# A graph network block: the recurrent cell with nodes on partitions instead of features

### What does this kernel compute?

```python
h   = relu(layernorm(x))                         # x: 64 graphs x 128 nodes x 128 features, float32
hc  = relu(bn1(conv1d(h^T, conv1_w)))            # 1 tap
x_conv = relu(bn2(conv1d(hc, conv2_w, pad=8)) + h^T)^T     # 17 taps
s   = h @ w_se.T + b_se                          # 3 columns
A   = exp(-(|s_n|^2 + |s_m|^2 - 2 s_n.s_m)) * adj
x_nmp = A @ relu(h @ w_msg.T + b_msg)
gi  = concat([x_conv, x_nmp]) @ w_ih.T + b_ih    # 256 -> 3 gates x 128
gh  = h @ w_hh.T + b_hh                          # 128 -> 3 gates x 128
r   = sigmoid(gi_r + gh_r)
z   = sigmoid(gi_z + gh_z)
n   = tanh(gi_n + r * gh_n)
out = x + (1 - z) * n + z * h
```

### What does the change do?

Nodes go onto the partitions for the whole cell. For each graph, 128 columns of h, nmp or conv (every fourth column, since the four graphs of a half are interleaved) are now the stationary side, and three weight matrices side by side, 384 columns, are the moving side. One graph has one PSUM bank: 128 columns for the input part of n, 256 for r and z, 128 for the hidden part of n. ScalarE writes the biases, broadcast over the partitions, into the bank before the products (`gate_seed`), and all products accumulate on them. A graph takes nine products of 384 columns. The gates are taken out in units of two graphs (the last pair's final two graphs are units of one). The transposes of the result are gone; in their place ScalarE computes h again with nodes on partitions (`h_nodes`), and VectorE makes the result from it and x in place. Two small bf16 matmuls per pair (`mark_written`) touch columns of a bank that nothing else had written. The bias loads, the order of operations on each engine and the buffers for nmp, rstd and norm_bias are adapted. Runs of removed lines that the listing above has are left out of the diff.

```diff
...
+        UNITS = [slice(0, 2), slice(2, 4), slice(4, 6), slice(6, 8)]
+        LAST_UNITS = UNITS[:3] + [slice(6, 7), slice(7, 8)]
+        def units(s):
+            return LAST_UNITS if s == NP - 1 else UNITS
+        def unit_count(s, u):
+            return len(UNITS) * s + u + 1
+        def before_unit(s, u):
+            return unit_count(s, u - 2) if u < 4 else unit_count(s, 1)
+        def slots(s, u):
+            first = units(s)[u].start % GB
+            return slice(first, first + units(s)[u].stop - units(s)[u].start)
...
+        def gate_bank(s, b):
+            if s == NP - 1 and b >= GB:
+                return (B_F0, B_F1, B_R, B_Z)[b - GB]
+            return (B_R, B_Z, B_HN, B_N)[b % GB]
+        def gate_cols(s, u, first, last):
+            graphs = units(s)[u]
+            b = gate_bank(s, graphs.start)
+            if graphs.stop - graphs.start == 1:
+                return bank[b][:, first:last].unsqueeze(1)
+            return banks[b // 2][:, :].rearrange("n (g c) -> n g c", g=2)[:, :, first:last]
...
+            def h_nodes(s, k):
+                if s == 0:
+                    act.wait_ge(w_lo_ready, splits_until("b"))
+                act.wait_ge(nbias_ready, s + 2 if s else k + 1)
+                if s > 0:
+                    act.wait_ge(y_ready, unit_count(s - 1, 2 * k + 1))
+                for b in range(k * GB, (k + 1) * GB):
+                    act.activation(h_rows[:, b, :], x_slots[s % 4][:, b, :], ACT.Relu, bias=norm_bias[s % 3][:, b:b + 1],
+                                   scale=rstd[s % 3][:, b:b + 1]).then_inc(nodes_ready, 1)
...
+            def gate_seed(s, b):
+                if s == 0 and b == 0:
+                    act.wait_ge(gate_bias_ready, 1)
+                if b >= GB and s == NP - 1:
+                    if b < GB + 2:
+                        act.wait_ge(nmplo_ready, 2 * s + 2)
+                    else:
+                        act.wait_ge(npre_ready, unit_count(s, 0))
+                elif b >= GB:
+                    act.wait_ge(npre_ready, unit_count(s, (b - GB) // 2))
+                elif s == 0:
+                    if b < 2:
+                        act.wait_ge(edge_ready, 2)
+                    else:
+                        act.wait_ge(nmplo_ready, b - 1)
+                else:
+                    act.wait_ge(npre_ready, unit_count(s - 1, 2 + b // 2))
+                    if s + 1 < NP and b < 2:
+                        act.wait_ge(edge_ready, 2 * (s + 1) + b + 1)
+                    if s + 1 < NP and b == 2:
+                        act.wait_ge(prime_done, s)
+                act.activation(bank[gate_bank(s, b)][:, :], gate_bias[:, :], ACT.Copy).then_inc(seed_ready, 1)
+            def gates_rz(s, u):
+                act.wait_ge(gru_done, unit_count(s, u))
+                wait(act, zn_ready, before_unit(s, u))
+                act.activation(t_rz[:, slots(s, u), :], gate_cols(s, u, RZ_COL, HN_COL), ACT.Tanh, scale=0.5
+                               ).then_inc(rz_ready, 1)
+            def gate_n(s, u):
+                act.wait_ge(npre_ready, unit_count(s, u))
+                act.activation(n_buf[:, slots(s, u), :], n_buf[:, slots(s, u), :], ACT.Tanh).then_inc(ngate_ready, 1)
...
-                    if s > 1:
-                        nmp_high(t, 0)
+                for b in range(GB):
+                    gate_seed(s, b)
+                if not ahead:
+                    gate_seed(s, GB)
+                    gate_seed(s, GB + 1)
+                h_nodes(s, 0)
+                h_nodes(s, 1)
                 conv_high(s, 0)
                 conv_high(s, 1)
                 if ahead:
-                    if s == 1:
-                        nmp_high(t, 0)
                     a1_high_sums(t)
                     a1_high_phases(t)
-                hh_n_half(s, 0)
+                if s + 2 < NP:
+                    x_normed(s + 2, 0)
+                gates_rz(s, 0)
+                gates_rz(s, 1)
+                if ahead:
+                    gate_seed(s, GB)
+                    gate_seed(s, GB + 1)
+                gate_n(s, 0)
+                if ahead:
+                    nmp_high(t, 0)
+                gate_seed(s, GB + 2)
+                gate_seed(s, GB + 3)
+                gate_n(s, 1)
                 if ahead:
                     nmp_high(t, 1)
-                gates(s)
+                if s + 2 < NP:
+                    x_normed(s + 2, 1)
+                gates_rz(s, 2)
+                gate_n(s, 2)
...
+            def n_hidden(s, u):
+                dve.wait_ge(rz_ready, unit_count(s, u))
+                wait(dve, y_ready, before_unit(s, u))
+                dve.scalar_tensor_tensor(n_buf[:, slots(s, u), :], t_rz[:, slots(s, u), 0:D], 1.0,
+                                         gate_cols(s, u, HN_COL, GC), ALU.add, ALU.mult).then_inc(hn_ready, 1)
+            def n_argument(s, u):
+                dve.wait_ge(hn_ready, unit_count(s, u))
+                hidden = n_buf[:, slots(s, u), :]
+                dve.scalar_tensor_tensor(hidden, hidden, 0.5, gate_cols(s, u, N_COL, N_COL + D), ALU.mult, ALU.add
+                                         ).then_inc(npre_ready, 1)
+            def n_gate_in(s, u):
+                n_hidden(s, u)
+                n_argument(s, u)
+            def z_times_h(s, u):
+                graphs = units(s)[u]
+                dve.wait_ge(rz_ready, unit_count(s, u))
+                dve.wait_ge(nodes_ready, PB * s + graphs.stop)
+                rows = h_rows[:, graphs, :]
+                dve.scalar_tensor_tensor(rows, t_rz[:, slots(s, u), D:2 * D], 1.0, rows, ALU.add, ALU.mult
+                                         ).then_inc(zh_ready, 1)
+            def add_x(s, u):
+                graphs = units(s)[u]
+                dve.wait_ge(zh_ready, unit_count(s, u))
+                rows = h_rows[:, graphs, :]
+                dve.scalar_tensor_tensor(rows, rows, 0.5, x_slots[s % 4][:, graphs, :], ALU.mult, ALU.add
+                                         ).then_inc(zx_ready, 1)
+            def z_side(s, u):
+                z_times_h(s, u)
+                add_x(s, u)
+            def z_times_n(s, u):
+                dve.wait_ge(ngate_ready, unit_count(s, u))
+                gate = n_buf[:, slots(s, u), :]
+                dve.scalar_tensor_tensor(gate, t_rz[:, slots(s, u), D:2 * D], 1.0, gate, ALU.subtract, ALU.mult
                                          ).then_inc(zn_ready, 1)
...
+            def result(s, u):
+                graphs = units(s)[u]
+                dve.wait_ge(zn_ready, unit_count(s, u))
+                dve.wait_ge(zx_ready, unit_count(s, u))
+                dve.scalar_tensor_tensor(x_slots[s % 4][:, graphs, :], n_buf[:, slots(s, u), :], -0.5, h_rows[:, graphs, :],
+                                         ALU.mult, ALU.add).then_inc(y_ready, 1)
+            def n_side(s, u):
+                z_times_n(s, u)
+                result(s, u)
...
             def gates(s):
...
+                n_gate_in(s, 0)
+                n_gate_in(s, 1)
+                z_side(s, 0)
+                z_side(s, 1)
...
+            def mark_written(t):
+                pe.wait_ge(msb_ready, 3 * t + 3)
+                first, last = (MSG_PARTS[2][1] - MSG_PARTS[2][0]) * MS, GC
+                middle = (first + last) // 2
+                for lo, hi in ((first, middle), (middle, last)):
+                    m = pe.matmul(bank[B_HN][:, lo:hi], ident_b[:, :], ident_b[:, 0:hi - lo], start=False, stop=True,
+                                  skip_group_check=True)
+                m.then_inc(prime_done, 1)
...
+            def gate_product(out, mat, hi, lo, b, stop, done=None):
+                high, low = by_graph(hi)[:, b], by_graph(lo)[:, b]
+                w_high, w_low = (w[:, mat:mat + 3, :].rearrange("i m o -> i (m o)") for w in (w_hi, w_lo))
+                pe.matmul(out, high, w_high, start=False, stop=False, skip_group_check=True)
+                pe.matmul(out, high, w_low, start=False, stop=False, skip_group_check=True)
+                final = pe.matmul(out, low, w_high, start=False, stop=stop, skip_group_check=True)
+                if done is not None:
+                    final.then_inc(done, 1)
+            def gru_hidden(s, graphs):
                 p = s % 2
...
                 for b in graphs:
-                    pe.matmul(bank[END_OUT_BANKS[1 + b]][:, 0:D], by_graph(z_h[1])[:, b], ident[:, :], start=True, stop=False)
-                pe.wait_ge(zn_ready, 2 * NP + i)
+                    k, at = b // GB, bank[gate_bank(s, b)]
+                    pe.wait_ge(seed_ready, PB * s + b + 1)
+                    gate_product(at[:, RZ_COL:GC], HH, h_hi[p][:, half(k)], h_lo[p][:, half(k)], b % GB, False)
+                    pe.wait_ge(nmplo_ready, 2 * s + k + 1)
+                    i = nmp_half(s, k)
+                    gate_product(at[:, N_COL:HN_COL], IH + 3, nmp_hi[i][:, :], nmp_lo[i][:, :], b % GB, False)
+            def gru_conv(s, graphs):
```

(148 more changed lines are left out.)

328 lines of the change are left out of this document (88 added, 240 removed).

### What does the profiler show before the change?

How to read it: one execution, slowest core, us unless ns; L and a number is a source line. 1 busy time by engine, 2 the same in 40 slices (tenths; PEclk the granted TensorE clock), 3 DMA queues, 4 the chain that set the end, 5 groups by cost and what they waited for, 6 DMA issues and landing times.

```text
span 312.4 us, 5842 instructions
## 1 busy us (share of the span) xinstructions
PE 294.6 (94%) x2030; PEld 268.2 (86%) x2030; DVE 257.0 (82%) x621; ACT 179.8 (58%) x330; POOL 25.9 (8%) x36
## 2 busy tenths in 40 slices
PE   6978679899899999999999999999999999999985
PEld 6877668699898999889998999899988999899864
DVE  6699997998999898978897789969897888755362
ACT  1676493799339851895449751994269554530340
POOL 7200300400002000200020000200020000100000
PEclk9999999999999999999999999999999999999996
DMA  6990049276057303930095106730292001001101
GB/s 187 254 206 4 1 123 218 66 150 121 2 132 168 106 3 86 192 111 17 2 216 132 58 3 136 165 105 2 52 213 74 0 21 49 3 0 39 31 13 54
DMA packets 28320, 27.45 MB, mean 88 GB/s; under 512 B 2532, under 2 KB 19956, under 8 KB 28164
## 3 DMA queue, kind: packets, MB, share of 16 engines
q1 hardware_dynamic: 27272, 26.62, 36.7%
q0 software_dynamic: 160, 0.07, 0.5%
q10 hardware_dynamic: 860, 0.40, 0.4%
HBM read 22.88 MB, written 4.19 MB: 87 GB/s over the span
## 4 chain that ended last, share of the span: by engine, by line
PE 79%; issue 8%; DVE 5%; DMA 3%; ACT 2%; SPq 1%; POOL 1%; DVEq 0%; POOLq 0%
PE bank L1131 21%; PE bank L1133 21%; PE bank L1132 21%; PE bank L1243 4%; PE bank L1212 3%; PE bank L1186 2%; PE bank L1301 2%; SPq L278 1%; DMA place<-in_x 1%; DMA edge_m<-in_L_gnn_conv_w 1%; PE bank L1233 1%; PE bank L1353 1%; ACT x_norm L410 1%; POOL rstd L349 1%; PE bank L1310 1%
## 5 line engine op out<-in xcount | busy, mean ns | idle before, releaser
L1131 PE MATMUL bank<-a_hi,w_hi 128*128 128x248 f32 (+2 forms) x328 | 93.8, 286 | 6.2 <-DVE w_lo L872 3.6
L1133 PE MATMUL bank<-a_hi,w_lo 128*128 128x248 f32 (+2 forms) x328 | 91.1, 278 | 0.0
L1132 PE MATMUL bank<-a_lo,w_hi 128*128 128x248 f32 (+2 forms) x328 | 91.0, 278 | 0.0
L1131 PEld LDWEIGHTS bank<-a_hi,w_hi 128*128 128x128 f32 x328 | 61.9, 189 | 8.0 <-issue 5.2
L1132 PEld LDWEIGHTS bank<-a_lo,w_hi 128*128 128x128 f32 x328 | 62.0, 189 | 0.6
L1133 PEld LDWEIGHTS bank<-a_hi,w_lo 128*128 128x128 f32 x328 | 61.8, 188 | 0.0
L349 POOL TENSOR_TENSOR rstd<-var_eps,halves 128x8 f32<-128x8 f32 (+1 forms) x9 | 14.1, 1569 | 199.9 <-DVE var_eps L681 199.9
L1131 PE MATMUL bank<-h_hi,w_hi 128*128 128x512 f32 x64 | 27.2, 425 | 0.7 <-ACT h_hi L437 0.6
L485 ACT ACTIVATE nmp_hi<-bank 128x512 fp32r<-128x512 f32 x16 | 9.5, 592 | 28.7 <-PE bank L1243 28.7
L1132 PE MATMUL bank<-h_lo,w_hi 128*128 128x512 f32 x64 | 25.4, 396 | 0.0
L1133 PE MATMUL bank<-h_hi,w_lo 128*128 128x512 f32 x64 | 25.3, 396 | 0.0
(11 more groups left out here) (157 smaller groups left out, 662.0 us busy)
## 6 DMA issues: line engine op xcount, KB each, us to landing
adj_in<-in_adj SPq DMA_DIRECT2D x64, 256.0 KB, 6.2
place<-in_x SPq DMA_DIRECT2D x32, 64.0 KB, 2.4
out<-x_slot SPq DMA_DIRECT2D x32, 64.0 KB
out<-place SPq DMA_DIRECT2D x30, 64.0 KB
x_slot<-in_x SPq DMA_DIRECT2D x28, 64.0 KB, 2.3
place<-in_L_gnn_conv_w SPq DMA_DIRECT2D x1, 1088.0 KB, 7.7
place<-in_L_gnn_w_ih SPq DMA_DIRECT2D x1, 384.0 KB, 5.9
x_slot<-in_x ACTq DMA_DIRECT2D x4, 64.0 KB, 2.3
```

The source lines that it names most:

```text
L1131: pe.matmul(out, w_hi[:, mat, :], hi, start=start, stop=False)
L1132: pe.matmul(out, w_hi[:, mat, :], lo, start=False, stop=False)
L1133: final = pe.matmul(out, w_lo[:, mat, :], hi, start=False, stop=stop)
```

### What were the times without the change?

| What | Value |
|---|---|
| time, median of three runs | 313.12 us (313.08 to 313.12) |
| span of the profiled execution | 312.4 us |
| PE busy | 294.6 us, 94% |
| DVE busy | 257.0 us, 82% |
| ACT busy | 179.8 us, 58% |
| stretch 150.10 to 184.40 us (one steady pair) | PE 34.30, DVE 29.46, ACT 21.44 us busy, PEclk 1.00 |
| stretch 0 to 47 us | PE 36.61, DVE 41.43, ACT 28.53 us busy |
| all waits of PE that the trace names | 14.0 us in all, the largest group 3.6 us |
| chain of waits that ended last | PE 79%, issue 8%, DVE 5%, DMA 3%, ACT 2% |

### Did it help?

Run time went up by 11.8%.

The change makes the kernel slower: 350.0 us (349.4 to 350.64, four runs) against 313.1 us. The ratio is 1.1184 with a 95% interval of 1.1161 to 1.1207. The profiled execution has a span of 348.0 us against 312.4.

The account below looks back on a forecast made before the run. PE was taken to bound the steady pairs. Gains of 5.8 us over seven pairs and 2.7 plus 0.5 at the end, summed to 9, less 2.5 for waits, gave 306.5 us, between 302 and 312.5.

Parts of the forecast that it names:

- What bounds the kernel: Steady pairs: PE is busy all 34.30 us, so what it sheds is gained if the other engines keep up.
- The products of the cell: Per pair, 54 products of 512 columns become 72 of 384 at 0.173 us; both sum to 12.4 us.
- the proviso: Cell products: the equal sum of 12.4 us holds only if the strided weight loads stay hidden.
- The transposes of the results: Per pair, eight transposes of 0.90 us go, two small matmuls add about 0.15; 0.8 us saved, 5.8 over seven pairs.
- The end: After PE's last cell product, a chain of 2.5 to 3 us saves 2.7 us, plus 0.5 for transposes inside the last products.
- More work on VectorE and ScalarE: Per pair, VectorE gets 1.9 us more and ScalarE some 6, to 31.4 and 27.5 of 33.5 us; both hidden by sum.
- The 2.5 us that I took off for waits: Deduction from the gain for PE waiting on bias seeds and VectorE's little slack; first two pairs may give nothing.
- The strongest way to the other side: VectorE becomes the bound, seven pairs at 36.2 us instead of 34.3, time near 323 us; slower had chance 0.10.
- The forecast gain of 9 us: Whole kernel: sum of gains from seven pairs (5.8 us) and the end (2.7 and 0.5 us), before deducting waits.

### Why was the prediction wrong?

The main cause of the slowdown is the load of the stationary side. In the changed kernel the stationary side of every product of the cell is each fourth column of a float32 tile, so each value lies in a 16-byte piece of SBUF of its own. Such a load paces TensorE at 0.2345 us per product, where the 384 columns need 0.175. The 576 products of the cell lose about 0.06 us each, 34 us in all, where the whole time grew by 36.9 us; what else was gained (transposes, end) and lost (above all waits in the first pairs and a later start) nearly cancels. Four runs show the cause: with adjacent columns (the wrong ones, with all work done) the products fell to 0.175 us and the time to 333.05, with every second column they did too (334.2 us), with a third of the moving columns left out the time hardly moved (347.7 us), and measured alone the price jumps from 0.179 to 0.233 us between steps of three and four elements. How much of it the time gives back depends on what waits next: 17 us with the old order of work on ScalarE and VectorE, 25 us with a better one (346.0 us with every fourth column, 320.8 with adjacent ones).

Point by point:

- **What bounds the kernel: right.** I said that PE bounds the steady pairs and that what it sheds there is gained. It held in both directions. PE (TensorE) stayed busy throughout a pair of eight graphs that grew from 34.27 to 38.01 us, and the kernel before with three of four result transposes left out took 308.7 us, 4.5 us less.
- **The products of the cell: this is the step that failed.** I put them at 0.173 us each, equal in sum to the old ones at 12.4 us per pair, "provided that the strided weight loads stay hidden". They weren't, and 0.173 became 0.2345, so the cell takes 17.05 us of a steady pair and not 12.4. I had treated the proviso as met, and the width of my range stood for waits instead. The step of four in the stationary side stood in the diff. The transposes of the kernel before had the same step, and their loads had longer records (209 ns against 140 for the transposes of x_norm) and a wider pace (0.1125 us against 0.099). No row before had a float32r load with that step, but plain float32 products had one: the eight slow products at the very end, which I had counted only as time to be saved. Each shows as two instructions of 128 moving columns, and their loads took 327 ns where those of the aggregation, with adjacent columns and else the same type and shape, took 191. From the trace of the kernel before (loads by group, then PE's timeline):

```profile
L1243 PEld LDWEIGHTS bank<-edge_m,ms_b 128*128 128x128 f32 x128 | 15.8, 191 | 1.5 <-issue 0.9
L1310 PEld LDWEIGHTS bank<-ident,place 128*128 128x128 f32 x8 | 2.0, 327 | 1.7 <-issue 1.7
```

```profile
305.75 1.10 PE L1313 MATMUL bank<-edge_m,place 128*128 128x128 f32 x4
306.68 1.10 PE L1310 MATMUL bank<-ident,place 128*128 128x128 f32 x4
```

The starts give 0.2325 us per instruction there and 0.10 us in the aggregation. That is the load record and the floor of the changed kernel, and it could have been read before the change. That the load is the reason in these products too was not tested by itself.

- **The transposes of the results: right in size.** I had put 0.8 us per pair on leaving them out. 0.90 us per pair for them and 0.08 us at the switch were gone; the two small matmuls cost less than 0.1 us.
- **The end: right.** From the start of the last product to that of the last result it took 2.75 us after and 5.78 before; I had taken 2.7 us off, and 0.5 for transposes among the last products.
- **More work on VectorE and ScalarE: right in size, wrong in where it hurts.** VectorE got 1.8 us per pair and ScalarE 5.75 (forecast: 1.9 and 6), though a bias copy took 0.60 us and not the 0.47 that I had put; the sum came out near by luck. In the changed kernel the slow loads hid it in every steady pair. It cost in the first pairs: PE waited 3.4 us for a bias copy and 1.6 us for x_norm, behind work that stood ahead on engines that take instructions in order; putting that work later, alone, gave 4 us (346.0 us). The 2.5 us that I took off for waits were too little even so, since the start added up to 2 us: one broadcast of a bias, now issued 1 us earlier, delayed the landing of the message weights from 3.4 to 5.2 us; issued later, it gave 1.5 us back (348.55 us).
- **The strongest way to the other side: wrong mechanism.** I named VectorE as the new bound, with 36.2 us per pair and a time near 323 us. VectorE was never the bound of the changed kernel (31.2 of 38.0 us). Nor was it with adjacent columns, where the time was 333.05 us and the largest waits of PE were 10.7 us in all for ScalarE's bias copies; with the work on both engines put in a better order as well it was 320.8 us, with 30.8 us of VectorE in a pair of 34.97. That this is close to 323 is luck.

The forecast gain of 9 us wouldn't have come with hidden loads either. With adjacent columns and the better order a steady pair has about 34.0 us of PE work without its waits (an estimate from the gaps between starts), against 34.27 before the change. The new cell's products take 12.8 us of it and the old ones 12.6, and some 0.9 us of waits were left. The best complete form, with all parts laid out graph by graph, took 318.2 us: the layout has to be paid for somewhere, there by nine more operations of VectorE per pair. Not settled is how much of its last 5 us each remaining wait holds; its second pair is 2 us longer than before, and its steady pairs 0.5 us each.

### What carries over to other kernels?

When a change swaps stationary and moving side, read the step of the new stationary side in bytes before counting columns. In float32r a step of 16 bytes or more put a floor of about 0.23 us under every product; steps of 8 and 12 bytes did not (0.173 and 0.179 us for 384 columns). Then look in the trace before for any load with that step, whatever its type: here 16 records of the old kernel had the floor. Where two layouts are needed, change the order while reading PSUM, which cost nothing here, and not in SBUF, where 512 columns at a step of 16 bytes cost 0.4 to 0.5 us more on ScalarE and in VectorE's two-operand operations, and 0.2 us more in VectorE's plain copies (0.62 against 0.42). And when a bottleneck goes away, expect the waits that it covered: here half of the 34 us was lost to them until the order changed.

### What did the runs show of the hardware?

- The floor of a strided load is flat: 0.233, 0.243 and 0.225 us at steps of 16, 32 and 64 bytes in float32r, and the same floor for 256 and 384 moving columns. In bf16 with 128 moving columns steps of 16 and 32 bytes cost only 10% (0.056 to 0.062 us), and a step of 8 bytes nothing.
- A step of two on the moving side of a float32r product took 0.340 us in place of 0.178. In the complete kernel whose first convolution read its moving side with a step, 512 columns took 0.28 us against 0.23, so a far smaller price for another pattern of steps; why they differ was not tested.
- In a run with adjacent columns PE worked for only 1.08 us out of 4.4, and over the next 5.6 us its granted clock was 0.53. I estimate from these two numbers that this lost about 2.6 us of work, as much again as the longest wait there (2.5 us).
- Transposes of 128 columns, in eight records, took 0.79 us whether they wrote PSUM in one piece or at a step of four.
